# A gate group in another order: half of product 4 on its own banks between products 0 and 2, and the copies of sA and sD in halves

## The edit

TensorE's order in a group becomes (0,0), (0,1), then in even groups p1 and in odd ones p4, then (4,0), (2,0), (2,1), (3,0), (3,1), (4,1), (5,0), (5,1), (6,0), (6,1). In even groups the other inner products move too: p2 goes from between the halves of product 2 to behind (3,1), p6 behind (4,1), p7 behind (5,0), p5 behind (5,1), and p3 stays between the halves of product 6. ScalarE copies sA and sD in two halves of 512 columns, each behind its own half product, and s_cp counts six copies per group in place of four. On VectorE the addition of p2 to sA moves into `dve_Si`, and `dve_Si` moves behind the outer sums of FB.

```diff
--- before.py
+++ after.py
@@ -57,16 +57,16 @@
 NOT = 11
 
 
-GATE_K = (0, 2, 3, 4, 5, 6)
-EVEN = ((0, 0), (0, 1), "p1", (2, 0), "p2", (2, 1), (3, 0), (3, 1), (4, 0), "p6", (4, 1), "p7",
-        (5, 0), "p5", (5, 1), (6, 0), "p3", (6, 1))
-ODD = ((0, 0), (0, 1), "p4", (2, 0), (2, 1), (3, 0), (3, 1), (4, 0), (4, 1), (5, 0), (5, 1), (6, 0),
-       (6, 1))
+GATE_SEQ = ((0, 0), (0, 1), (4, 0), (2, 0), (2, 1), (3, 0), (3, 1), (4, 1), (5, 0), (5, 1), (6, 0),
+            (6, 1))
+EVEN = ((0, 0), (0, 1), "p1", (4, 0), (2, 0), (2, 1), (3, 0), (3, 1), "p2", (4, 1), "p6", (5, 0), "p7",
+        (5, 1), "p5", (6, 0), "p3", (6, 1))
+ODD = ((0, 0), (0, 1), "p4") + GATE_SEQ[2:]
 P_NO = {"p1": 1, "p2": 2, "p6": 3, "p7": 4, "p5": 5, "p3": 6, "p4": 7}
 
 
 def m_no(g, k, h=1):
-    return 12 * g + 2 * GATE_K.index(k) + h + 1
+    return 12 * g + GATE_SEQ.index((k, h)) + 1
 
 
 def ys_done(k):
@@ -359,22 +359,25 @@
                 TE.wait_ge(s_spz, 5)
             else:
                 TE.wait_ge(s_g, 2 * (g - 2) + 2)
-        elif k == 2 and h == 0:
-            TE.wait_ge(s_ws, 4 * g + 2)
-            TE.wait_ge(s_cp, 4 * g + 1)
+        elif k == 2:
+            TE.wait_ge(s_cp, 6 * g + 1 + h)
+            if h == 0:
+                TE.wait_ge(s_ws, 4 * g + 2)
+                if g == 0:
+                    TE.wait_ge(s_xs, 4)
+        elif k == 3:
+            TE.wait_ge(s_cp, 6 * g + 3 + h)
+        elif k == 4:
+            if h == 0:
+                TE.wait_ge(s_ws, 4 * g + 3)
+                if g:
+                    TE.wait_ge(s_c, 2 * (g - 1) + 2)
             if g == 0:
-                TE.wait_ge(s_xs, 4)
-        elif k == 3:
-            TE.wait_ge(s_cp, 4 * g + 2 + h)
-        elif k == 4 and h == 0:
-            TE.wait_ge(s_ws, 4 * g + 3)
-            if g:
-                TE.wait_ge(s_c, 2 * (g - 1) + 2)
-            else:
-                TE.wait_ge(s_xs, 8)
-        elif k == 5 and h == 0:
-            TE.wait_ge(s_ws, 4 * g + 4)
-            TE.wait_ge(s_cp, 4 * g + 4)
+                TE.wait_ge(s_xs, 5 + 3 * h)
+        elif k == 5:
+            TE.wait_ge(s_cp, 6 * g + 5 + h)
+            if h == 0:
+                TE.wait_ge(s_ws, 4 * g + 4)
         elif k == 6 and h == 0:
             TE.wait_ge(s_c, 2 * g + 1)
         for kt in range(8):
@@ -598,10 +601,12 @@
         act_wraw(0)
         for g in range(NG):
             A = 0 if g % 2 == 0 else 3
-            AC.wait_ge(s_m, m_no(g, 0))
             if g:
                 AC.wait_ge(s_f, 2 * g)
-            AC.activation(out=sA[:, :], in_=pair(A), func=AF.Copy).then_inc(s_cp, 1)
+            for h in range(2):
+                AC.wait_ge(s_m, m_no(g, 0, h))
+                AC.activation(out=sA[:, h * 512:(h + 1) * 512], in_=bank(2 * A + h),
+                              func=AF.Copy).then_inc(s_cp, 1)
             if g == NG - 1:
                 act_wo(0)
             if g in XS_AT:
@@ -620,8 +625,10 @@
                 AC.wait_ge(s_asl, 32 * (k + 1))
                 AC.activation(out=a_s[:, :], in_=a_s[:, :], func=AF.Exp,
                               scale=negA[:, k // 3:k // 3 + 1]).then_inc(s_a, 1)
-            AC.wait_ge(s_m, m_no(g, 3))
-            AC.activation(out=sD[:, :], in_=pair(A), func=AF.Copy).then_inc(s_cp, 1)
+            for h in range(2):
+                AC.wait_ge(s_m, m_no(g, 3, h))
+                AC.activation(out=sD[:, h * 512:(h + 1) * 512], in_=bank(2 * A + h),
+                              func=AF.Copy).then_inc(s_cp, 1)
             if g == 0:
                 act_softplus(4)
             if g % 2 == 0:
@@ -844,7 +851,9 @@
         VE.wait_ge(s_S, 4 * i + 1)
         VE.tensor_sub(out=Si[:, 0], in0=v[:, 1, 4:8], in1=Si[:, 1]).then_inc(s_S, 1)
         VE.wait_ge(s_S, 4 * i + 2)
+        VE.wait_ge(s_i, 5 * i + 1)
         VE.wait_ge(s_p, 7 * i + P_NO["p2"])
+        VE.tensor_add(out=sA[:, 0:512], in0=sA[:, 0:512], in1=bank(3)).then_inc(s_i, 1)
         VE.tensor_add(out=w[:, 1, 0:4], in0=Si[:, 0], in1=w[:, 1, 0:4]).then_inc(s_S, 1)
         VE.tensor_sub(out=w[:, 1, 4:8], in0=w[:, 1, 4:8], in1=Si[:, 0]).then_inc(s_S, 1)
 
@@ -951,14 +960,10 @@
     def dve_gate():
         for g in range(NG):
             i = g // 2
-            VE.wait_ge(s_cp, 4 * g + 1)
+            VE.wait_ge(s_cp, 6 * g + 2)
             if g % 2 == 0:
                 VE.wait_ge(s_p, 7 * i + P_NO["p1"])
                 VE.tensor_add(out=sA[:, 0:512], in0=sA[:, 0:512], in1=bank(2)).then_inc(s_i, 1)
-                VE.wait_ge(s_i, 5 * i + 1)
-                VE.wait_ge(s_p, 7 * i + P_NO["p2"])
-                VE.tensor_add(out=sA[:, 0:512], in0=sA[:, 0:512], in1=bank(3)).then_inc(s_i, 1)
-                dve_Si(i)
             else:
                 vchain(VE.tensor_add(out=sA[:, :], in0=sA[:, :], in1=dN[:, :]))
                 VE.wait_ge(s_p, 7 * i + P_NO["p4"])
@@ -972,14 +977,16 @@
                 dve_outer123(g // 4 - 1)
             if g > 1 and g % 4 == 1:
                 dve_outer4(g // 4 - 1)
+            if g % 2 == 0:
+                dve_Si(i)
+            if g == 0:
+                dve_dt(4)
             if g + 1 < NG:
                 dve_ws12(g + 1)
-            if g == 0:
-                dve_dt(4)
             if g in SCAN_AT:
                 dve_scan(SCAN_AT[g])
             VE.wait_ge(s_m, m_no(g, 4))
-            VE.wait_ge(s_cp, 4 * g + 4)
+            VE.wait_ge(s_cp, 6 * g + 6)
             VE.tensor_add(out=sD[:, :], in0=sD[:, :], in1=pair(2)).then_inc(s_c, 1)
             if g + 1 < NG:
                 dve_ws3(g + 1)
```

## The program it belongs to

```python
def reference(x, W_in, W_out, log_A, W_dt, b_dt, w_gate, w_up, w_down, s_gate, s_up, s_down):
    xn = layernorm(x)                                   # x: (4, 4096, 2048)
    # recurrence
    xp = einsum('btd,ed->bte', xn, W_in)
    dt = softplus(einsum('btd,hd->bth', xp, W_dt) + b_dt)
    a = exp(dt[..., None] * -exp(log_A))
    ys = scan(a, xp)                                    # y_t = a_t * y_(t-1) + x_t
    attn = einsum('btd,ed->bte', ys, W_out)
    # feed-forward, int8 weights, 2048 -> 8192 -> 2048
    gate = silu((xn @ w_gate) * s_gate)
    up = (xn @ w_up) * s_up
    ffn = ((gate * up) @ w_down) * s_down
    return x + attn + ffn
```

## Baseline

| what | value |
|---|---|
| time, three runs | 2838.56, 2839.74 (median), 3382.18 us |
| profiled execution, its own time | 2836.82 us |
| its span, slowest core (of 2819.7 to 2835.3) | 2835.3 us |
| granted TensorE clock, mean of each core | 0.994 to 0.996 |

### One profiled run, no edit

The page is one execution under the profiler, slowest core; times in us unless marked ns, Lnnn a source line. Parts: engine busy times, 40 slices in busy tenths (PEclk is TensorE's granted clock), DMA queues, the critical chain, the costliest instruction groups (busy, mean ns, idle before and its releaser), DMA issues.

```text
span 2835.3 us, 36317 instructions; the slowest of 8 cores (2819.7 to 2835.3 us)
## 1 busy us (share of the span) xinstructions
PE 2737.8 (97%) x12848; PEld 1239.0 (44%) x12848; DVE 1599.9 (56%) x1879; ACT 736.1 (26%) x874; POOL 176.0 (6%) x285
## 2 busy tenths in 40 slices
PE   5999999999999999999999999999999999999998
PEld 3544444444444444444444444444444444444443
DVE  3332456666656666666666666652225458656765
ACT  3353233433333333333433333320000100000100
POOL 1000000000000000000000000000000001000111
PEclk8999999999999999999999999999999999999999
DMA  9742145467676655555564655559991778767793
GB/s 203 194 155 85 61 111 168 135 151 173 169 146 174 155 143 137 151 150 146 135 158 128 132 157 144 139 163 282 313 308 65 225 209 180 193 238 177 187 244 45
DMA packets 205040, 469.66 MB, mean 166 GB/s; under 512 B 16672, under 2 KB 119360, under 8 KB 178880
## 3 DMA queue, kind: packets, MB, share of 16 engines
q1 hardware_dynamic: 129936, 247.50, 28.8%
q0 software_dynamic: 40464, 138.56, 21.1%
q10 hardware_dynamic: 34464, 81.28, 12.4%
HBM read 280.47 MB, written 165.97 MB: 157 GB/s over the span
## 4 chain that ended last, share of the span: by engine, by line
PE 83%; DMA 7%; DVE 4%; issue 3%; ACT 2%; DVEq 0%; ACTq 0%; SPq 0%; POOL 0%; POOLq 0%
PE ps L381 41%; PE ps L511 20%; PE ps L325 9%; PE ps L459 8%; PE ps L422 4%; DMA wr<-wgu 4%; DMA Wb<-t_scr 3%; ACT sA L604 2%; PE ps L311 1%; DVE Wb L1039 1%; PE ps L300 0%; DVE stat L752 0%; DVE FB L1012 0%; DVE sB L1007 0%; DVE SO L926 0%
## 5 line engine op out<-in xcount | busy, mean ns | idle before, releaser
L511 PE MATMUL ps<-Wb,Fs 128*128 128x512 f16 x3136 | 679.5, 380 | 7.9 <-DVE vA L1116 7.7
L381 PE MATMUL ps<-T,wop 128*128 128x512 f16 x2048 | 457.5, 379 | 33.0 <-ACT sA L604 33.0
L511 PEld LDWEIGHTS ps<-Wb,Fs 128*128 128x128 f16 x3136 | 306.9, 98 | 380.4 <-issue 12.4
L381 PE MATMUL ps<-X,wop 128*128 128x512 f16 x2048 | 468.1, 379 | 0.0
L381 PEld LDWEIGHTS ps<-T,wop 128*128 128x128 f16 x2048 | 195.8, 98 | 289.2 <-issue 62.5
L381 PEld LDWEIGHTS ps<-X,wop 128*128 128x128 f16 x2048 | 200.4, 98 | 241.6 <-issue 0.2
L381 PE MATMUL ps<-T,wr 128*128 128x512 f16 x1024 | 236.7, 379 | 1.3 <-DVE sD L983 1.3
L325 PE MATMUL ps<-X,win 128*128 128x512 f16 x1024 | 234.7, 383 | 1.3 <-ACT X L540 1.3
L381 PE MATMUL ps<-X,wr 128*128 128x512 f16 x1024 | 231.5, 379 | 0.0
L459 PE MATMUL ps<-wo,ysT 128*128 128x512 bf16 x1024 | 221.2, 379 | 0.0
L731 ACT ACTIVATE vA<-ps 128x512 f32<-128x512 f32 x56 | 33.4, 597 | 619.5 <-PE ps L511 619.5
(11 more groups left out here) (126 smaller groups left out, 2557.5 us busy)
## 6 DMA issues: line engine op xcount, KB each, us to landing
wr<-wgu POOLq DMA_DIRECT2D x64, 1024.0 KB, 7.6
Fs<-f_scr SPq DMA_DIRECT2D x56, 1024.0 KB, 19.5
t_scr<-wt SPq DMA_DIRECT2D x64, 512.0 KB, 6.7
f_scr<-FB SPq DMA_DIRECT2D x64, 512.0 KB, 5.2
Wb<-t_scr SPq DMA_DIRECT2D x32, 1024.0 KB, 15.5
f_scr<-SO SPq DMA_DIRECT2D x48, 512.0 KB, 3.7
Wb<-wd POOLq DMA_DIRECT2D x24, 1024.0 KB, 12.6
y_out<-ot POOLq DMA_DIRECT2D x80, 256.0 KB, 9.9
```

The lines of the kernel that those rows point to most:

```text
L381: inst = TE.matmul(bank(2 * pb + h), lhs[:, kt, :], rhs[:, kt, h * 512:(h + 1) * 512], start=first and kt == 0, stop=(kt == 7), skip_group ...
L511: inst = TE.matmul(bank(base + t), F[:, kt, t * P:(t + 1) * P], W[:, kt, :], start=fresh and kt == 0, stop=(kt == 15), skip_group_check=no ...
```

## Timing with the edit

Faster: a run takes 1.3% less time than it did.

The changed kernel takes 2797.62 to 2805.24 us; the ratio to the kernel before is 0.9871, 95% interval 0.9847 to 0.9894, some 37 us less. The profiled execution took 2803.66 us.

A forecast was written before the change was run, and what follows sets the result against it. The prediction took TensorE to set the time in the gate stage, stopping once per group for ScalarE's copy of sA. From 2840 us it took off 43 and added 3 allowed back: 2800 us, range 2790 to 2818.

The forecast's parts named there:

- The loss is larger than the idle entry: Before product 2 in each gate group: each stop loses 0.63 us, of which the profile counts 0.46; about 43 us in all.
- a product in the gap: Before product 2: (4,0), 1.73 us of work, fills the gap and (2,0) starts after half the copy, closing it in all groups.
- The even groups: VectorE's additions on wr start 1.3 us later, sD ends near 1007.1, (6,0) starts at 1008.2: about 1.1 us to spare.
- I allow 3 us in all: Gate stage: time returned where late transfers use up the roughly 1.1 us to spare before (6,0); 3 us in all.
- main term: Gate stage, TensorE's stops before product 2 for ScalarE's copy of sA: closing them in all groups takes 43 us off the path.

## Afterwards

### Why the prediction was right in its sum, and which step missed

**The main cause.** The time fell by 1.3% (ratio 0.9871) because TensorE no longer stops before product 2, the second product of each gate group, for ScalarE's copy of sA: 63 stops and 33.0 us of idle in the profile before, none after on any core, and a gate stage that went from 1571.4 to 1534.3 us on the mean of the cores. The prediction named that stop and no other; 2800 us was forecast and 2803.66 us measured in the profiled execution.

**The loss is larger than the idle entry.** The prediction priced a stop at 0.63 us, not at the 0.46 us that the profile books as idle, and all of them at 43 us. That held. Counted from the start of one product to the start of the next, less 0.216 us for each matmul, the stops cost 42.9 us before on the mean of the eight cores, where the idle entries add up to 32.2, and nothing after. The Trainium skill, in "Perfetto Trace Analysis", section "Identifying the Most-Contended Engine", says that the busy share of matmuls is no good measure of how close a kernel is to its roofline, since pipelined instructions look smaller in the trace, and uses the busy share of the weight loads and the share of peak FLOPs instead. The traces agree on the matmuls: their busy time moved by 3 us (2737.8 to 2734.7) where the span fell by 33.2. The share of the weight loads read 44% both times, too; what showed the late starts of product 6, which the matmul rows hide, was the idle time ahead of its weight loads, 12.9 us after against 1.7 before.

**The mechanism: a product in the gap.** The prediction credited both the product put into the gap and the start after half a copy. Each alone does it, or nearly: with sA copied in halves in the old order the kernel took 2801.37 to 2804.18 us (ratio 0.9883) and kept sA waits of 2.0 to 5.6 us per core; with the new order and whole copies it took 2796.97 to 2799.91 us (0.9869) and the sA waits were 0.3. Together they gave 0.9871. The two get there differently: the halves leave 6.6 us of the stops, from start to start, and delay no other product by more than 1 us over before; the order leaves none of them, but delays others. The halves of sD bought nothing that can be seen: the waits for sD are 4.7 us with whole copies and 4.3 with halves.

**The even groups.** For these the prediction had VectorE's addition to sD done 7.5 us after (3,1), the second half of product 3, and product 6, which needs it, starting 8.6 us after (3,1). Measured in an even group after: 7.3 us and 8.64 us, with no delay. That step held: late starts of product 6 in even groups come to 0.2 us on the mean of the cores.

**The step that missed: "I allow 3 us in all".** About 11 us came back, and not where the prediction looked. It worked out VectorE's room in the even groups alone. In the odd groups the move of (4,0), the first half of product 4, cut the time between (3,1) and product 6 from 6.9 to 5.2 us, and VectorE needs 5.2 us there for two sums of weights, the scan and sD: product 6 starts late, mostly by 0.20 us, in 22 to 30 of the 32 odd groups, 5.8 us on the mean of the cores. Moving those two sums behind sD in odd groups took 8.3 us out of the stage, 5.4 of them at product 6, and brought 2785.94 to 2789.47 us against the change's 2795.56 to 2800.18 and one of 2826.58 on the same chip. In the same way product 5, which needs the copy of sD, has only (4,1) between it and (3,1) in odd groups: the waits for that copy grew from 0.6 to 4.3 us on the mean of the cores (from start to start product 5 is late by 5.6 us, 0.7 before), and they vanish on every core when the exponential ahead of the copy is left out.

**What hid the miss.** Something was gained that the prediction had not counted: the inner product p6 now runs later, and its waits for Si, the weights that VectorE prepares for it, fell from 4.7 to 1.4 us on the mean of the cores. That comes with the order: the new order alone left 1.1 us of them, the halves of sA alone 5.3. The sum from start to start, on the mean of the cores, is 42.9 at product 2, 3.8 at p6 and 1.2 at product 6 in even groups, less 5.8 at product 6 in odd groups and 4.9 at product 5: 37.2 us, where the stage lost 37.1. So the forecast of a 40 us gain was close because its main term was right, and partly by luck, because a gain that it had not counted made up for nearly half of what came back.

Left open: how much of the time the exponential's delay costs, as the kernel without it has two times only.

### What to carry to other kernels

A wait that recurs between two products on the same accumulator was closed here in either of two ways, by independent work in the gap or by a copy in halves, and the smaller edit alone gave as much: try it first. The work in the gap went further once VectorE's sums had been moved to suit it (ratio 0.9837, 0.9824 to 0.985, against 0.9883, 0.9864 to 0.9903, for the halves alone). Work pulled ahead into a gap is missing from where it stood; look for the engine whose slack it had been there, in every variant of the loop body, odd and even. And price a short stop from start to start of the neighbours, not from the idle column.

### What the runs showed of the hardware

A stop can cost more than itself. After the 2.67 us stop for sD at 721 us, TensorE's granted clock fell. Windows of the changed kernel (length, busy time of each engine with its count, then PEclk, the granted clock as a share of full speed, DMA share, GB/s):

```profile
715.00:721.00 6.00, 6.00 (x28) 2.54 (x26) 1.38 (x2) 0.88 (x2) 0.00 (x0) 1.00 0.77 180
723.60:727.40 3.80, 3.71 (x10) 1.43 (x11) 3.42 (x5) 2.75 (x3) 1.57 (x3) 0.55 0.15 23
727.40:735.00 7.60, 7.60 (x37) 3.41 (x36) 6.49 (x8) 1.11 (x1) 1.06 (x2) 1.00 1.04 166
```

At full clock before the stop, 0.55 in the 3.8 us behind it, so most of that stretch went at the lower level of 1.2 GHz, then 1.00 again. The 16 matmuls from 723.68 took 5.14 us to the next product where they take 3.45 at full clock, 1.69 us more, about the price of eight matmuls at half speed (8 x 0.216 = 1.73). The length of the stop alone does not decide it: in the changed kernel run again, in the same group, a stop of 2.38 us on core 6 was followed by a granted clock of 0.55 over the next 3.8 us and one of 2.61 us on core 5 by 1.00. Which stops are followed by it is not settled by these runs.

ScalarE's change of table cost 1.28 us and no visible rest: the exponential began 0.01 us after the load ended (720.72 + 1.28, then 722.01), and in the odd group shown above the load began 0.01 us after the copy ahead of it had ended:

```profile
958.99 0.60 ACT L619 ACTIVATE sB<-ps 128x512 f32<-128x512 f32 x1 [1.13 <-PE ps L384]
959.60 1.28 ACT L626 ACT_TABLE_LOAD   x1
960.90 0.93 ACT L626 ACTIVATE a_s<-a_s,negA 128x768 f32<-128x768 f32 x1
```

The Trainium skill, "ScalarE: Activation LUTs", section "What ACT_TABLE_LOAD costs", gives the same 1283 ns for the load and adds about 1380 ns of draining for every switch. The traces agree on the load; the draining is not in them, and here the measurement decides: a switch cost the load alone.
